# Cross attention on one core: reordered last iterations, a third slot for x, and moved weight splits

## What was changed

A third slot takes in tiles of x, and three are loaded ahead of the loop. The tiles of x are split at the end of each iteration's list on ScalarE and GpSimd, and the first ten are placed in other iterations (none in iteration 4). The splits of the five output weight tiles are spread over iterations 4 and 5 and dealt otherwise to GpSimd (0, 1, 3) and VectorE (2, 4). Value tile 5 is written to bank 1 instead of 5. The loops end three iterations early, and the work of the last three is written out: output tile 32 ahead of attention 38 and the scores of 39, output tiles 33 and 34 in banks 4 and 5, the tiles 35 to 38 in banks 0 to 3, and three of the four-k-tile parts, not two, ahead of the last attention product.

```diff
--- before.py
+++ after.py
@@ -45,9 +45,10 @@
 ROWS = [(r, min(P, CTX - r)) for r in range(0, CTX, P)]
 
 V_ORDER = [(A, 0), (BB, 0), (A, 1), (A, 2), (A, 3), (A, 4), (BB, 1), (BB, 2), (BB, 3), (BB, 4)]
-V_BANK = [2, 3, 5, 6, 7, 5] + 4 * [LATE_V_BANK]
+V_BANK = [2, 3, 5, 6, 7] + 5 * [LATE_V_BANK]
 FIRST_V = 6
 V_SLOTS = 3
+XSLOTS = 3
 STAGES = 7
 RSLOTS = 3
 
@@ -106,7 +107,7 @@
         prob = (work[:, 0:PCOLS], work[:, PCOLS:2 * PCOLS])
         pT = work[:, 2 * PCOLS:3 * PCOLS].rearrange("p (i t n) -> p i t n", i=2, t=TT)
         assert 3 * PCOLS + C <= STAGES * C
-        xstage = sbuf("xstage", [P, 2, S], F32)
+        xstage = sbuf("xstage", [P, XSLOTS, S], F32)
         io = sbuf("io", [P, RSLOTS * S], F32)
         warm = io[:, 0:P]
         v_out = [io[:, i * PART[A][1]:(i + 1) * PART[A][1]] for i in range(V_SLOTS)]
@@ -124,7 +125,7 @@
 
 
         stage_in = [sem(f"stage_in{i}") for i in range(STAGES)]
-        xstage_in = [sem(f"xstage_in{i}") for i in range(2)]
+        xstage_in = [sem(f"xstage_in{i}") for i in range(XSLOTS)]
         resid_in = [sem(f"resid_in{i}") for i in range(RSLOTS)]
         late_in = [sem(f"late_in{i}") for i in range(G)]
         out_stored = [sem(f"out_stored{i}") for i in range(RSLOTS)]
@@ -162,7 +163,7 @@
         X_TILES = (B - 1) * G
 
         def x_iteration(n):
-            return (0, 0, 0, 1, 1)[n] if n < G else n - 3
+            return (0, 0, 0, 1, 1, 2, 3, 5, 6, 6)[n] if n < 2 * G else n - 3
 
         def x_tiles(u):
             return [n for n in range(X_TILES) if x_iteration(n) == u]
@@ -170,7 +171,7 @@
 
         V_IN = {0: (6,), 1: (7,), 2: (8,), 3: (9,)}
         WO_UNIT = 4
-        WO_POOL, WO_DVE = (0, 2, 4), (1, 3)
+        WO_POOL, WO_DVE = (0, 1, 3), (2, 4)
 
         def unit(u):
             return 0 <= u < UNITS
@@ -207,9 +208,10 @@
 
             def load_x(n):
                 b, k = n // G + 1, n % G
-                if n >= 2:
-                    sp.wait_ge(xl_done, n - 1)
-                sp.dma_start(xstage[:, n % 2, :], xT_t[k][:, b * S:(b + 1) * S]).then_inc(xstage_in[n % 2], 16)
+                if n >= XSLOTS:
+                    sp.wait_ge(xl_done, n - XSLOTS + 1)
+                sp.dma_start(xstage[:, n % XSLOTS, :], xT_t[k][:, b * S:(b + 1) * S]
+                             ).then_inc(xstage_in[n % XSLOTS], 16)
 
             def store_v(n):
                 h, r = V_ORDER[n]
@@ -245,8 +247,8 @@
 
             sp.dma_start(bias_sb[:, :], bias).then_inc(bias_in, 16)
             sp.dma_start(wo_scratch, wo).then_inc(wo_copied, 16)
-            load_x(0)
-            load_x(1)
+            for n in range(XSLOTS):
+                load_x(n)
             for n in range(2):
                 store_v(n)
             wait_v_stored(0)
@@ -260,7 +262,7 @@
                 b, g = u // G, u % G
                 if u - 6 >= 0:
                     store_tile(u - 6)
-                for n in (x_tiles(0)[2:] if u == 0 else []) + x_tiles(u + 1):
+                for n in x_tiles(u + 1):
                     load_x(n)
 
                 if b == 0 and g >= 2:
@@ -333,7 +335,7 @@
             def x_lo(n):
                 b, k = n // G + 1, n % G
                 pool.wait_ge(xh_done, n + 1)
-                nc.gpsimd.tensor_tensor(x_s[b % 2][:, LO, k, :], xstage[:, n % 2, :],
+                nc.gpsimd.tensor_tensor(x_s[b % 2][:, LO, k, :], xstage[:, n % XSLOTS, :],
                                         x_s[b % 2][:, HI, k, :].bitcast(F32), ALU.subtract).then_inc(xl_done, 1)
 
             def wo_lo(k):
@@ -341,20 +343,26 @@
                 nc.gpsimd.tensor_tensor(wo_s[:, LO, k, :], wo_s[:, LO, k, :].bitcast(F32),
                                         wo_s[:, HI, k, :].bitcast(F32), ALU.subtract).then_inc(wol_pool, 1)
 
-            for u in range(-2, UNITS):
+            for u in range(-2, UNITS - 3):
                 if unit(u + 1):
                     normalise(u + 1, 1)
-                if 0 <= u < UNITS - 1:
+                if unit(u):
                     attention_lo(u)
+                if u == WO_UNIT:
+                    wo_lo(WO_POOL[0])
                 if u == WO_UNIT + 1:
+                    wo_lo(WO_POOL[2])
+                normalise(u + 2, 0)
+                if u == WO_UNIT:
                     wo_lo(WO_POOL[1])
-                    wo_lo(WO_POOL[2])
                 for n in x_tiles(u):
                     x_lo(n)
-                if unit(u + 2):
-                    normalise(u + 2, 0)
-                if u == WO_UNIT:
-                    wo_lo(WO_POOL[0])
+
+            normalise(UNITS - 2, 1)
+            attention_lo(UNITS - 3)
+            attention_lo(UNITS - 2)
+            normalise(UNITS - 1, 0)
+            normalise(UNITS - 1, 1)
 
 
         @block.scalar
@@ -406,10 +414,10 @@
 
             def x_hi(n):
                 b, k = n // G + 1, n % G
-                act.wait_ge(xstage_in[n % 2], 16 * (n // 2 + 1))
+                act.wait_ge(xstage_in[n % XSLOTS], 16 * (n // XSLOTS + 1))
                 if k == 0 and b >= 2:
                     act.wait_ge(q_ready, (b - 1) * G)
-                nc.scalar.activation(x_s[b % 2][:, HI, k, :], xstage[:, n % 2, :], ACT.Copy).then_inc(xh_done, 1)
+                nc.scalar.activation(x_s[b % 2][:, HI, k, :], xstage[:, n % XSLOTS, :], ACT.Copy).then_inc(xh_done, 1)
 
             def wo_hi(k):
                 act.wait_ge(wo_in[k], 16)
@@ -436,25 +444,27 @@
             move_queries(2)
             move_v(4)
             move_v(5)
-            for u in range(UNITS):
+            for u in range(UNITS - 3):
                 attention_hi(u)
+                if u == WO_UNIT + 1:
+                    for k in range(2, G):
+                        wo_hi(k)
+                exponentials(u + 2, 0)
+                if u == WO_UNIT:
+                    wo_hi(0)
+                exponentials(u + 2, 1)
+                move_queries(u + 3)
+                if u == WO_UNIT:
+                    wo_hi(1)
+                for n in V_IN.get(u, ()):
+                    move_v(n)
                 for n in x_tiles(u):
                     x_hi(n)
-                if unit(u + 2):
-                    exponentials(u + 2, 0)
-                if u == WO_UNIT:
-                    wo_hi(0)
-                    wo_hi(1)
-                    wo_hi(2)
-                if unit(u + 2):
-                    exponentials(u + 2, 1)
-                if unit(u + 3):
-                    move_queries(u + 3)
-                for n in V_IN.get(u, ()):
-                    move_v(n)
-                if u == WO_UNIT:
-                    wo_hi(3)
-                    wo_hi(4)
+            attention_hi(UNITS - 3)
+            attention_hi(UNITS - 2)
+            exponentials(UNITS - 1, 0)
+            exponentials(UNITS - 1, 1)
+            attention_hi(UNITS - 1)
 
 
         @block.vector
@@ -520,28 +530,36 @@
                 split_lo(n)
             for n in range(KV_LOADS + G, LOADS):
                 split_lo(n)
-            for u in range(-2, UNITS):
+            for u in range(-2, UNITS - 3):
                 if u == 6:
                     dve.wait_ge(bias_in, 16)
                 if u - 6 >= 0:
                     output(u - 6, u - 6, OBANK)
                 if unit(u + 1):
                     transpose(u + 1, 0)
-                if u == UNITS - 1:
-                    output(LATE - 1, LATE - 1, OBANK)
-                    last_attention_lo()
-                if unit(u + 2):
-                    shift(u + 2, 0)
-                    shift(u + 2, 1)
+                for i in range(2):
+                    shift(u + 2, i)
+                if u == WO_UNIT + 1:
+                    wo_lo(WO_DVE[0])
                 if unit(u + 1):
                     transpose(u + 1, 1)
+                inverse_sums(u + 2, 0)
                 if u == WO_UNIT + 1:
                     wo_lo(WO_DVE[1])
-                if unit(u + 2):
-                    inverse_sums(u + 2, 0)
-                    inverse_sums(u + 2, 1)
-                if u == WO_UNIT:
-                    wo_lo(WO_DVE[0])
+                inverse_sums(u + 2, 1)
+            output(LATE - 4, LATE - 4, OBANK)
+            transpose(UNITS - 2, 0)
+            transpose(UNITS - 2, 1)
+            output(LATE - 3, LATE - 3, OBANK)
+            shift(UNITS - 1, 0)
+            shift(UNITS - 1, 1)
+            inverse_sums(UNITS - 1, 0)
+            inverse_sums(UNITS - 1, 1)
+            output(LATE - 2, LATE - 2, VBANK)
+            transpose(UNITS - 1, 0)
+            transpose(UNITS - 1, 1)
+            output(LATE - 1, LATE - 1, VBANK + 1)
+            last_attention_lo()
             for n, (m, bank, cols) in enumerate(END_PARTS):
                 output(LATE + m, LATE + n, bank, cols)
 
@@ -589,8 +607,6 @@
                 bank = V_BANK[n]
                 if n < 5:
                     pe.wait_ge(k_moved, (3, 4, 6, 7, 8)[n])
-                elif n < FIRST_V:
-                    pe.wait_ge(v_moved, 3)
                 else:
 
```

(52 more changed lines are left out.)

## What the kernel has to compute

```python
q = _heads(x @ to_q_w)                      # 20 heads of 32
k, v = _heads(ctx @ to_k_w), _heads(ctx @ to_v_w)
s = einsum('bhqd,bhkd->bhqk', q, k) / sqrt(32)
p = softmax(s, axis=-1)
out = _merge(einsum('bhqk,bhkd->bhqd', p, v))
out = out @ to_out_w + to_out_b + x
```

## Where the time went without the edit

| what | before |
|---|---|
| median of 3 runs, us | 470.46 (469.39 to 472.27) |
| the profiled execution's own time, us | 471.78 |
| its span, us | 469.8 |
| mean granted TensorE clock | 0.993 |
| PE busy, us | 458.1 (98%) |
| DVE / ACT / POOL busy, us | 318.2 / 180.4 / 199.6 |
| chain that ended last: PE | 94% |

### Profiler output for the unedited kernel

How to read it: one execution, slowest core, us unless ns; L and a number is a source line. 1 busy time by engine, 2 the same in 40 slices (tenths; PEclk the granted TensorE clock), 3 DMA queues, 4 the chain that set the end, 5 groups by cost and what they waited for, 6 DMA issues and landing times.

```text
span 469.8 us, 15308 instructions
## 1 busy us (share of the span) xinstructions
PE 458.1 (98%) x6833; PEld 382.5 (81%) x6833; DVE 318.2 (68%) x486; ACT 180.4 (38%) x302; POOL 199.6 (42%) x165
## 2 busy tenths in 40 slices
PE   8999999899799999999999999999999999998997
PEld 8999898788678788878887888788887888786786
DVE  5862262666997678767786788777876787677413
ACT  6864132543743343434343444334433433233100
POOL 3000033746785545454646454545555543433300
PEclk9999999899999999999999999999999999999899
DMA  8993211223733234223423343224322422121413
GB/s 302 353 317 144 65 51 32 81 83 85 240 95 87 87 109 127 89 87 107 123 94 87 96 127 102 86 82 126 118 85 70 130 83 64 46 84 54 144 61 112
DMA packets 32523, 53.02 MB, mean 113 GB/s; under 512 B 5194, under 2 KB 12842, under 8 KB 32426
## 3 DMA queue, kind: packets, MB, share of 16 engines
q1 hardware_dynamic: 32458, 52.05, 35.1%
HBM read 39.96 MB, written 13.70 MB: 114 GB/s over the span
## 4 chain that ended last, share of the span: by engine, by line
PE 94%; DVE 2%; DMA 2%; issue 1%; ACT 0%; SPq 0%
PE psum L611 59%; PE psum L665 11%; PE psum L644 9%; PE psum L599 7%; PE psum L553 7%; DMA arena<-wo_scratch 1%; DMA work<-wk 1%; DVE arena L463 1%; DVE work L478 1%; DVE smax L476 0%; DVE work L495 0%; DVE ssum L484 0%; SPq L289 0%; DVE io L514 0%; ACT arena L367 0%
## 5 line engine op out<-in xcount | busy, mean ns | idle before, releaser
L611 PE MATMUL psum<-arena 128*128 128x512 f32 (+1 forms) x1215 | 288.3, 394 | 2.8 <-DVE work L478 1.8
L611 PEld LDWEIGHTS psum<-arena 128*128 128x128 f32 x1215 | 224.9, 190 | 52.0 <-DVE work L478 1.9
L324 POOL TENSOR_TENSOR work<-work,ssum 128x616 f32<-128x616 f32 x80 | 96.5, 1227 | 106.3 <-DVE ssum L486 106.3
L495 DVE STREAM_TRANSPOSE work<-work 128x640 f32<-128x640 f32 x80 | 67.1, 839 | 41.7 <-PE psum L665 41.3
L330 POOL TENSOR_TENSOR arena<-attention,arena 128x512 fp32r<-128x512 f32 x39 | 50.4, 1292 | 94.5 <-ACT arena L405 94.5
L389 ACT ACTIVATE work<-work 128x616 f32<-128x616 f32 x80 | 57.6, 721 | 74.9 <-DVE work L478 74.9
L476 DVE TENSOR_REDUCE smax<-psum 128x8 f32<-128x616 f32 x80 | 63.5, 794 | 20.9 <-PE psum L644 20.7
L403 ACT ACTIVATE attention<-psum 128x512 f32<-128x512 f32 x39 | 23.3, 597 | 139.3 <-PE psum L665 139.3
L478 DVE TENSOR_TENSOR work<-psum,smax 128x616 f32<-128x616 f32 x80 | 64.0, 801 | 2.7
L665 PE MATMUL psum<-work,values 32*32 32x128 f32 x3840 | 59.4, 278 | 4.7 <-ACT queries L393 2.6
L665 PEld LDWEIGHTS psum<-work,values 32*32 32x32 f32 x3840 | 44.9, 103 | 21.9 <-issue 17.7
(11 more groups left out here) (23 smaller groups left out, 123.5 us busy)
## 6 DMA issues: line engine op xcount, KB each, us to landing
xstage<-xT SPq DMA_DIRECT2D x37, 256.0 KB, 4.3
io<-xT SPq DMA_DIRECT2D x35, 256.0 KB, 3.8
outT<-io SPq DMA_DIRECT2D x35, 256.0 KB, 2.7
values<-v_scratch SPq DMA_DIRECT2D x96, 40.0 KB
work<-wk SPq DMA_DIRECT2D x8, 320.0 KB, 4.5
work<-wv SPq DMA_DIRECT2D x8, 320.0 KB, 5.5
work<-ctxT SPq DMA_DIRECT2D x8, 308.0 KB, 4.5
work<-xT SPq DMA_DIRECT2D x8, 256.0 KB, 4.5
```

The lines of the kernel that those rows point to most:

```text
L324: nc.gpsimd.tensor_tensor(p, p, rows8(ssum, i).unsqueeze(3).broadcast_to([P, TT, 2, KEYS]), ALU.mult).then_inc(norm_done, 1)
L495: nc.vector.transpose(pT[:, i, :, :].rearrange("p t n -> p (t n)"), half_prob(u, i)).then_inc(tr_done, 1)
L611: last = nc.tensor.matmul(psum[:, bank, cols], w[:, a, k, m * P:(m + 1) * P], moving[:, c, k, cols], start=(k == 0 and i == 0), stop=(k == ...
```

## Timing with the edit

The edit saved 1.4% of the run time.

| what | before | after |
|---|---|---|
| median, us | 471.37 (469.39 to 472.57, 4 runs) | 464.35 (464.26 to 466.36, 4 runs) |
| ratio after/before, 95% interval | | 0.9855 [0.9814, 0.9897] |
| span of the profiled execution, us | 469.8 | 462.3 |
| its mean granted TensorE clock | 0.993 | 1.0 |
| PE busy, us | 458.1 | 455.1 |

The change won 7.0 us by the medians and 7.5 us between the two profiled executions. The number of TensorE instructions is the same (6833).

A forecast was written before the change was run, and what follows sets the result against it. TensorE was taken to bound the kernel, busy for 458.1 of 469.8 us. The terms 0.6 + 1.5 + 1.5 + 1.8 + 2.7 + 1.6 gave 9.7 us, taken as 8.9: 461.6 us, range 459.0 to 465.0.

The forecast's parts named there:

- The end: Last iterations: output products 32 and 34 lose waits of 1.76 and 0.94 us, and a slow stretch costing 1.6 us goes.
- Value tile 5 in bank 1: First attention product: it no longer waits for value tile 5's copy, whose bank it doesn't use; 0.6 us.
- The third slot for x: Second attention product: with x last in the list too, 1.5 us idle and some 1.5 us of slow clock go.
- x last in the lists of ScalarE and GpSimd: Query product of a new batch: GpSimd's later remainder of x still about 2 us early, less in iterations 2 and 7.
- The output weights' splits: Iteration splitting output weights: query-copy wait of 2.56 us falls to about 1.1, 1.5 us won; first output product some 0.3.
- the first output product: Part of the output weights' step: some 0.3 us won in this product, beside 1.5 us at the query-copy wait.
- The sum: Whole kernel: 0.6 + 1.5 + 1.5 + 1.8 + 2.7 + 1.6 = 9.7 us won, of which 8.9 us was taken.
- The allowance of 0.8 us for the median: Whole kernel: 8.9 us taken, not 9.7, as the median run, 1.3 us faster, may have one slow stretch less.

## Looking back

### Why the prediction was nearly right in size, and where its steps failed

The forecast was 461.6 us, with a range of 459.0 to 465.0 us; 464.35 us was measured. That is inside the range near its upper end, and two terms of the sum were wrong by more than a microsecond each.

The main cause of the gain is the rewritten end. TensorE bounds the kernel (98% busy), and from the start of attention product 37 to its last product it takes 33.45 us after the change and 38.04 us before: 4.6 of the 7.5 us between the two traces. Run by itself, the new end took the median from 470.8 to 467.1 us; the change without it stood at 469.5 us against 464.4 us with it. Which of the end's edits (the order of output product 32, the other banks, the third four-k-tile part) gives how much was not separated.

- **The end, forecast 4.3 us, measured 4.6 us.** The step named two waits, 1.76 us for the shift of unit 39 and 0.94 us for an output bank, and 1.6 us of slow clock behind the first. All three are gone. That the slow stretch there came with the wait was tested: with seven unused products put into the wait, in the one execution traced, the 15 products behind it took 3.69 us, not 5.29 us, though they started no earlier. This doesn't settle it: the median fell by 0.7 us where 1.6 us was expected, and a stretch of 5.28 us came behind another wait in the same execution.
- **Value tile 5 in bank 1, forecast 0.6 us, measured 0.8 us** up to the first attention product; its wait of 0.63 us went. No run isolated it. But from the start of the value products ahead of it to that attention product it takes 9.17 us in both traces with bank 5 and 8.47 or 8.48 us in all six with bank 1, so 0.7 us is firm; the rest lies earlier, where the executions differ anyway.
- **The third slot for x, forecast 1.5 us of wait ahead of attention product 1 and 1.5 us of slow clock behind it, measured 1.6 and 1.4 us.** The slow clock is not there in every execution: with the new end alone the wait was 1.68 us and no slow stretch followed. With two slots and the new order TensorE waited 3.94 us and the kernel took 470.8 us, as long as before. With three slots and x in front again it took 463.35 us. So the slot did it. The prediction named slot and order together as the cause; the order has no part in it.
- **x last in the lists of ScalarE and GpSimd, forecast to cost nothing, measured 1.3 us.** This is the step that failed: the estimate that the remainder of x is "still about 2 us early" for the query product of a new batch, less in iteration 2. In iteration 2 it was 1.18 us late. The estimate gave a reason for GpSimd's list only, and none for ScalarE's. In iterations 0 to 3 a value tile follows, and its copy stands ahead of x in the list, so that x waits for TensorE's own last product of the iteration. The trace after shows the chain, timeline 84 to 99 us:

```profile
94.21 0.38 ACT L390 ACTIVATE io<-psum 128x256 f32<-128x256 f32 x1 [2.17 <-PE psum L615]
94.49 1.14 ACT L420 ACTIVATE arena<-xstage 128x512 fp32r<-128x512 f32 x2
...
95.19 2.50 POOL L338 TENSOR_TENSOR arena<-xstage,arena 128x512 fp32r<-128x512 f32 x2 [1.05 <-ACT arena L420]
```

  ScalarE waits 2.17 us for the value tile, splits two tiles of x, GpSimd makes both remainders up to 97.69 us, and the query product starts at 97.83 us. With x back in front of the lists the wait is gone and the median 1.0 us lower. In the later batches, where no value tile follows, x was early enough, as forecast: TensorE's iterations there take 9.5 us, as before.
- **The output weights' splits, forecast 1.8 us, measured 0.4 us** over the two iterations (1.45 won, 1.03 lost). The wait for the query copy fell from 2.56 to 1.10 us, and 1.1 us was forecast to stay. Some 0.4 to 0.5 us of this isn't the spread's: with the splits put back the wait was 2.05 us, and with the new end alone, where all of the front is the old one, 2.14 us. In the profiled execution before, ScalarE had also stood 0.40 us for the DMA of a weight tile. (Of the first ten tiles of x only two changed their iteration, tile 7 from 4 to 5 and tile 8 from 5 to 6.) The term that was mis-sized is the first output product: it was to gain 0.3 us and lost 1.0 us. It and the query product take 8.47 us, from 122.96 to 131.43, where they took 7.44 us before (126.94 to 134.38). Two of the five remainders come too late for it. The trace after, timeline 112 to 134 us:

```profile
125.86 1.57 POOL L343 TENSOR_TENSOR arena<-arena 128x640 fp32r<-128x640 f32 x1
126.19 1.93 DVE L473 TENSOR_TENSOR arena<-arena 128x640 fp32r<-128x640 f32 x1
...
128.17 1.22 PEld L627 LDWEIGHTS psum<-arena 128*128 128x128 f32 x6 [0.57 <-DVE arena L473]
...
129.71 0.77 DVE L473 TENSOR_TENSOR arena<-arena 128x640 fp32r<-128x640 f32 x1
...
130.53 0.97 PE L627 MATMUL psum<-arena 128*128 128x512 f32 x3 [0.70 <-DVE arena L473]
```

  VectorE's remainder of weight tile 2 takes 1.93 us where the next one takes 0.77 us. It began while GpSimd's ran (up to 127.43 us) and ended 0.69 us behind it, as if it had stood until then. The Trainium skill has it so, in "SBUF — State Buffer", section "SBUF: two separate sides": a VectorE operation with two SBUF inputs and a GpSimd operation that reads SBUF take turns at a shared pair of ports, each holding it for its whole instruction. The trace agrees, and so does that of the kernel before: there a remainder of VectorE took 1.95 us and ended 0.68 us behind GpSimd's. In the trace after, the delay pushes the transpose, the sums and the remainder of tile 4 back, and TensorE waits for that one too. That this delay of 1.2 us is the whole loss of 1.0 us fits the rows; no run took it away.

  That is by two traces. In the medians the new spread is worth more, 2.4 us: with the splits put back the kernel took 466.8 us. None of its 10 executions ran at the full clock, and in its trace the longer wait for the query copy (2.05 us) was followed by 1.5 us of slow clock. Without this slow clock the two iterations would take 17.8 to 18.2 us, an estimate, against 18.2 us in the kernel after. So the 2.4 us are slow stretches that come less often; the step forecast 1.8 us without any.
- **The sum.** 9.7 us were worked out and 8.9 us stated, for the chance that the median run before had one slow stretch less than the profiled one; 7.0 us came. The two misses, 1.3 and 1.4 us, are the difference between 9.7 us and the 7.5 us of the traces, less 0.5 us that the end, the value tile and the slot gave over. The allowance of 0.8 us for the median had the right sign: over 42 executions the kernel before had a median of 471.3 us, 0.4 us below the profiled one's 471.8 us. Of these 42, 17 had a granted clock of 0.996 with spans of 467.1 to 468.8 us, and four had one of 0.982 with about 473.7 us, while the profiled one stood between them at 0.993 and 469.8 us.

### What to carry to other kernels

When an operation is moved to the end of an engine's list, look at every iteration in which something else also stands at that end, above all something that waits for the bounding engine: early iterations often have work that the steady state lacks. When work is spread over two iterations, follow the last consumer and not only the first, and look at what the engines that share it do at that moment. Where TensorE bounds the kernel, a wait of it may cost more than its length, so count the clock behind it, but as a chance rather than a certainty.

### What the runs showed of the hardware

A wait of TensorE was sometimes followed by a stretch at a granted clock of 0.50, the lower of its two levels (1.2 GHz; the other is 2.4 GHz), though it was busy throughout that stretch. The kernel before, by windows; columns are the window, its length, busy time of PE, PEld, DVE, ACT and POOL with counts, granted clock, DMA share and GB/s:

```profile
432.00:433.00 1.00, 0.00 (x0) 0.00 (x0) 0.96 (x2) 0.00 (x0) 1.00 (x1) 1.00 0.65 205
433.00:434.00 1.00, 0.66 (x3) 0.57 (x4) 0.99 (x2) 0.68 (x1) 0.15 (x1) 1.00 0.17 61
434.00:435.00 1.00, 1.00 (x5) 0.77 (x4) 0.98 (x2) 0.18 (x2) 0.00 (x0) 0.65 0.00 0
435.00:436.00 1.00, 1.00 (x4) 0.81 (x3) 1.00 (x2) 0.57 (x1) 0.00 (x0) 0.50 0.00 0
436.00:437.00 1.00, 1.00 (x4) 0.72 (x4) 0.96 (x3) 0.00 (x0) 0.43 (x1) 0.50 0.00 0
437.00:438.00 1.00, 1.00 (x4) 0.84 (x3) 0.35 (x2) 0.00 (x0) 1.00 (x2) 0.65 0.00 0
```

TensorE is idle from 431.6 to 433.34 us, works at the full clock for a moment, and is then at half, for parts of the windows from 434 and 437 us and all of the two between. In the eight traces of this study every slow stretch stood behind a wait. Waits of 1.5 to 3.9 us had one behind them in 6 of 8 cases (with 1.54, 1.76 twice, 2.05, 2.14 and 3.94 us; without 1.68 and 2.56 us), waits of 1.1 to 1.2 us in 1 of 10, shorter ones in none. Each stretch cost about 1.6 us. The same kernel differs in this from one execution to the next: the kernel before ran at a granted clock of 1.00 once and at 0.982 to 0.996 in 41 of 42 executions, and its times spread over 7.9 us; with x in front and three slots, where no wait behind the first attention product is longer than 1.10 us, all four executions ran at 1.00 and lay within 0.44 us. The Trainium skill, "TensorE: Matmul & The Clock Gate", section "Part 1: The HAM clock gate", says that the gate follows the engine's recent activity and that its place in time isn't tied to the kernel's start, so that one kernel differs from run to run. The runs agree that it differs, by the clocks above; that its place isn't tied to the start no run here shows. What sets the exact wait at which it falls isn't settled here.
